# Attention scores from two parts in float32r in place of three parts in bfloat16

**Profile.** The page is one execution under the profiler, slowest core; times in us unless marked ns, Lnnn a source line. Parts: engine busy times, 40 slices in busy tenths (PEclk is TensorE's granted clock), DMA queues, the critical chain, the costliest instruction groups (busy, mean ns, idle before and its releaser), DMA issues.

```text
span 1209.0 us, 18605 instructions
## 1 busy us (share of the span) xinstructions
PE 925.8 (77%) x5720; PEld 534.2 (44%) x5720; DVE 858.5 (71%) x2094; ACT 719.5 (60%) x1308; POOL 556.3 (46%) x556
## 2 busy tenths in 40 slices
PE   1455798988779895888779895888779895988763
PEld 1333354544445453544445453544445453544332
DVE  5223887889569974889569974889559974877824
ACT  4143768666557675666557675576557675666510
POOL 2745723573168515673168514674068614250220
PEclk9857999999989998999989998999989998999955
DMA  2105413440143213330143212440143212430000
GB/s 38 33 6 137 99 29 84 95 91 1 45 99 93 53 29 80 89 90 0 44 106 80 58 29 71 97 90 0 44 98 87 59 25 72 96 89 1 14 8 21
DMA packets 73301, 71.92 MB, mean 59 GB/s; under 512 B 44075, under 2 KB 65048, under 8 KB 73240
## 3 DMA queue, kind: packets, MB, share of 16 engines
q1 hardware_dynamic: 68344, 68.23, 23.8%
q0 software_dynamic: 4896, 3.05, 1.7%
HBM read 9.65 MB, written 4.97 MB: 12 GB/s over the span
## 4 chain that ended last, share of the span: by engine, by line
PE 26%; DVE 21%; POOL 20%; issue 19%; SPq 6%; ACT 4%; DMA 2%; DVEq 1%; POOLq 0%; ACTq 0%
DVE negmax L1074 12%; PE slot L1542 9%; POOL rows_flat L552 7%; SPq L397 6%; PE o_acc L1555 5%; PE slot L1439 4%; PE slot L1432 3%; ACT e_flat L858 3%; POOL rows_flat L563 2%; POOL qparts L606 2%; DVE qparts L1143 2%; PE slot L1426 2%; PE slot L1590 2%; DMA ks<-kparts 1%; DVE s_txt L1086 1%
## 5 line engine op out<-in xcount | busy, mean ns | idle before, releaser
L1074 DVE TENSOR_REDUCE negmax<-slot 123x1 f32<-123x861 f32 x448 | 467.2, 1048 | 204.6 <-PE slot L1542 185.9
L858 ACT ACTIVATE e_flat<-slot,negmax 123x861 f32<-123x861 f32 x448 | 437.0, 976 | 289.0 <-DVE negmax L1074 286.2
L1542 PE MATMUL slot<-ks,qs 128*123 128x512 bf16 (+1 forms) x1792 | 415.4, 361 | 141.2 <-ACT e_flat L858 125.2
L1542 PEld LDWEIGHTS slot<-ks,qs 128*123 128x123 bf16 x1792 | 224.1, 139 | 325.2 <-ACT e_flat L858 196.6
L1555 PE MATMUL o_acc<-e_flat,vs 123*32 123x349 f32 (+1 forms) x1792 | 188.8, 538 | 5.5 <-DVE vs L1102 4.8
L552 POOL DMA_INDIRECT rows_flat<-in_L_txt_tables,ids_now x153 | 158.3, 1035 | 62.7 <-issue 62.7
L631 POOL PARTITION_ALL_REDUCE edge<-edge x8 | 3.0, 377 | 225.3 <-issue 225.3
L1555 PEld LDWEIGHTS o_acc<-e_flat,vs 123*32 123x32 f32 x1792 | 47.7, 110 | 109.6 <-issue 97.0
L858 ACT ACTIVATION_READ_ACCUMULATOR e_flat<-slot,negmax 123x1 f32 x448 | 87.1, 194 | 0.0
L715 ACT ACTIVATE kparts<-rest_k 128x861 bf16<-128x861 f32 x32 | 29.4, 920 | 70.9 <-POOL rest_k L366 68.7
L1432 PE MATMUL slot<-nT,wqkv 96*128 96x349 f32 (+1 forms) x128 | 56.5, 568 | 16.4 <-ACT e_flat L858 15.4
(11 more groups left out here) (217 smaller groups left out, 1382.7 us busy)
## 6 DMA issues: line engine op xcount, KB each, us to landing
qs<-qparts SPq DMA_DIRECT2D x256, 107.6 KB
ks<-kparts SPq DMA_DIRECT2D x256, 107.6 KB
patches<-in_x SPq DMA_DIRECT2D x120, 49.0 KB
out<-o_c SPq DMA_DIRECT2D x16, 196.0 KB
rows_flat<-in_L_txt_tables,ids_now POOLq DMA_INDIRECT x153
out<-o_c SPq DMA_DIRECT2D x8, 215.2 KB
e_flat<-in_L_attn_W_qkv SPq DMA_DIRECT2D x1, 192.0 KB
h_all<-text SPq DMA_DIRECT2D x8, 19.2 KB
```

The costliest lines, as they stand in the source:

```text
L858: j.drain(act.activation(e[:, s % 2, h, :, :], j.tile[0:P, 0:NU].rearrange("p (t q) -> p t q", t=T), ACT.Exp, bias=negmax[:, s % 2, h:h + ...
L1074: dve.tensor_reduce(out=negmax[:, s % 2, h:h + 1], in_=j.tile[0:P, 0:NU], axis=AX.X, op=ALU.max, negate=True).then_inc(negmax_ready, 1)
L1542: ins = pe.matmul(j.tile[0:P, a:z], qs[g][:, h, r, t * P:(t + 1) * P], ks[g][:, h, r, a:z], start=(r == 0), stop=(r == 1))
```

**Timings so far.**

| what | value |
|---|---|
| time, median of 3 runs | 1224.69 us (1212.27 to 1225.1) |
| span of the profiled execution | 1209.0 us |
| PE busy (matmul) | 925.8 us, 77% |
| DVE busy | 858.5 us, 71% |
| ACT busy | 719.5 us, 60% |
| POOL busy | 556.3 us, 46% |
| DMA moved | 71.92 MB, of which 107.6 KB in each of the issues to `qs` and `ks` |
| chain that ended last, by engine | PE 26%, DVE 21%, POOL 20%, issue 19%, SP queue 6%, ACT 4% |

**Computes.**

```python
q, k, v = (to_heads(q), to_heads(k), to_heads(v))
gate = jax.nn.sigmoid(to_heads(x @ W_gate.T + b_gate))
scores = jnp.einsum('bhid,bhjd->bhij', q, k) * D ** (-0.5)
attn = jax.nn.softmax(scores, axis=-1)
out = jnp.einsum('bhij,bhid->bhjd', attn, v) * gate
```

**Change tried.** q and k are split into two parts. ScalarE copies the upper part straight from the projection's slot into a float32r tile (`hi`), and VectorE subtracts it from the slot into `lo`, which frees the slot. No float32 copy is made, and no third part. DMAs place the two parts in the four blocks (q: upper, upper, lower, lower; k: upper, lower, upper, lower), with the same number of bytes as before. The scores are one round of float32r matmuls over 862 columns (one of zeros added) instead of two rounds of bfloat16 over 861. `hz` has tiles of its own, and the masks lie in `hi` and `lo`. Hunks that only drop semaphores or adjust counts are left out.

```diff
         uT = sb("uT", [KP, NU])
         nT = sb("nT", [KP, NU])
 
-        qparts = sb("qparts", [128, 3, NU], BF16)
-        kparts = sb("kparts", [128, 3, NU], BF16)
-        rest = {k: sb(f"rest_{k}", [128, NU]) for k in "qk"}
-        qs = [sb(f"qs{g}", [128, HQ, 2, NU], BF16) for g in range(2)]
-        ks = [sb(f"ks{g}", [128, HQ, 2, NU], BF16) for g in range(2)]
+        hi = {k: sb(f"hi_{k}", [128, NU + 1], F32R) for k in "qk"}
+        lo = {k: sb(f"lo_{k}", [128, NU + 1]) for k in "qk"}
+        qs = [sb(f"qs{g}", [128, HQ, NU], F32R) for g in range(2)]
+        ks = [sb(f"ks{g}", [128, HQ, NU + 1], F32R) for g in range(2)]
         v = [sb(f"v{g}", [P, T, HQ * DH]) for g in range(2)]
         gate = [sb(f"gate{g}", [128, NU]) for g in range(2)]
         e_flat = sb("e_flat", [128, 2 * HQ * NU])
...
         w_tok = sb("w_tok", [P, T])
 
 
-        less = [(qparts, kparts)[t // 3][0:P, t % 3, :] for t in range(T - 1)] + [sb("less_last", [P, NU], BF16)[:, :]]
+        less = [(hi["q"], lo["q"], hi["k"], lo["k"])[t // 2][0:P, :].bitcast(BF16)[:, (t % 2) * (NU + 1):(t % 2) * (NU + 1) + NU]
+                for t in range(T)]
         above_cnt = sb("above_cnt", [P, T])
         cand = sb("cand", [P, T])
         edge = sb("edge", [P, 2])
...
         ties = sb("ties", [P, 2])
         limit = sb("limit", [P, 3])
         take = sb("take", [P, 3, T])
-        hz = [rest[k] for k in "qk"]
+        hz = [sb(f"hz{g}", [128, NU]) for g in range(2)]
         hT = [pn_flat[:, 0:NU], rows_flat[:, 0:NU]]
         ys = sb("ys", [P, T, D])
         o_c = [sb(f"o_c{c}", [P, T, D]) for c in range(3)]
...
             load_w(wh[D:D + 1, :], one(p["L0_ffn_b1"]))
             assert count == [NTW, NW], count
 
-            def place(g, side, h, r):
-
-                parts, dst = ((qparts, qs[g]), (kparts, ks[g]))[side]
-                i, j = PARTS[r][0][side], PARTS[r][1][side]
-                src = parts[DH * h:DH * h + DH, i:j + 1:max(j - i, 1), :] if j > i else \
-                    parts[DH * h:DH * h + DH, i:i + 1, :].to_broadcast([DH, 2, NU])
-                load(dst[DH * r:DH * r + DH, h, :, :], src, placed[h])
-
-            def place_quad(g, turn):
-
-
-                for ready, side, r in ((q_top_ready, 0, 0), (k_top_ready, 1, 2), (q_mid_ready, 0, 1), (k_mid_ready, 1, 3)):
-                    sp.wait_ge(ready, turn + 1)
+            def word(a):
+                return a.bitcast(F32)
+
+            def place(g, name, h, part, rows_):
+
+                dst = {"q": qs, "k": ks}[name][g]
+                for r in rows_:
+                    load(word(dst[DH * r:DH * r + DH, h, 0:NU]), word(part[name][DH * h:DH * h + DH, 0:NU]), placed[h])
+
+            def place_quad(body, b, g, turn):
+
+                for name, rows_ in (("q", (0, 1)), ("k", (0, 2))):
+                    sp.wait_ge(hi_ready[name], turn + 1)
                     for h in range(HQ):
-                        place(g, side, h, r)
-                sp.wait_ge(q_parts_ready, turn + 1)
-                sp.wait_ge(k_parts_ready, turn + 1)
-                for h in range(HQ):
-                    for side, r in ((0, 2), (0, 3), (1, 0), (1, 1)):
-                        place(g, side, h, r)
+                        place(g, name, h, hi, rows_)
+                for name, rows_ in (("q", (2, 3)), ("k", (1, 3))):
+                    Job(body, f"{name}{g}", b).wait_drained(sp)
+                    for h in range(HQ):
+                        place(g, name, h, lo, rows_)
 
             def place_text(b):
                 sp.wait_ge(text_ready, b + 1)
...
                 pool.tensor_tensor(h_all[:, b, :, :], h_all[:, b, :, :],
                                    bf_rep[0:P, :].unsqueeze(1).to_broadcast([P, T, D]), ALU.add).then_inc(hub_ready, 1)
 
-            def low_part(parts, k, mid_ready, parts_ready, turn):
-
-                pool.wait_ge(mid_ready, turn + 1)
-                pool.tensor_tensor(parts[:, 2, :], rest[k][:, :], parts[:, 1, :], ALU.subtract).then_inc(parts_ready, 1)
-
-            def low_parts(turn):
-                low_part(qparts, "q", q_mid_ready, q_parts_ready, turn)
-                low_part(kparts, "k", k_mid_ready, k_parts_ready, turn)
-
             def make_base(b):
 
                 pool.wait_ge(w_ready, b + 1)
...
                     make_base(b - 1)
                 if nxt:
                     sum_text(b + 1)
-                low_part(qparts, "q", q_mid_ready, q_parts_ready, 2 * b + 1)
-                low_part(kparts, "k", k_mid_ready, k_parts_ready, 2 * b + 1)
                 if nxt:
                     finish_norm("y", b + 1, y2, PI, y_normed)
                     patch_scales(b + 2)
...
                     find_edge(b - 1)
                 if nxt:
                     make_hub(b + 1)
-                    low_part(qparts, "q", q_mid_ready, q_parts_ready, 2 * b + 2)
-                    rests(pool, "k", 2 * b + 2)
-                    low_part(kparts, "k", k_mid_ready, k_parts_ready, 2 * b + 2)
                     gather(b + 2, range(0, NS // 2))
                 if prev:
                     finish(body, b, b - 1, 0)
...
                 j.wait_drained(act)
                 act.sem_inc(embedded[name[1]])
 
-            def evict_query_key(body, b, k, g, turn):
-
-                j = Job(body, f"{k}{g}", b)
-                j.wait_filled(act)
+            def high_part(body, b, k, g, turn):
+
+                Job(body, f"{k}{g}", b).wait_filled(act)
 
                 wait_placed(act, turn)
-                if g == 0:
-
-                    wait(act, gelu_ready, 2 * b)
-                j.drain(copy(rest[k][:, :], j.tile[:, 0:NU]))
-
-            def top_part(body, b, k, g):
-
-                Job(body, f"{k}{g}", b).wait_drained(act)
-                parts, ready = {"q": (qparts, q_top_ready), "k": (kparts, k_top_ready)}[k]
-                copy(parts[:, 0, :], rest[k][:, :]).then_inc(ready, 1)
-
-            def mid_part(k, turn):
-
-                parts, rest_ready, ready = {"q": (qparts, q_rest_ready, q_mid_ready),
-                                            "k": (kparts, k_rest_ready, k_mid_ready)}[k]
-                act.wait_ge(rest_ready, turn + 1)
-                copy(parts[:, 1, :], rest[k][:, :]).then_inc(ready, 1)
+                copy(hi[k][:, 0:NU], Job(body, f"{k}{g}", b).tile[:, 0:NU]).then_inc(hi_ready[k], 1)
 
             def evict_values(body, b, g):
 
...
                 j = Job(body, f"C{3 + g}", c)
                 j.wait_filled(act)
 
-                act.wait_ge((q_parts_ready, k_parts_ready)[g], turn)
+                wait(act, gelu_ready, START + turn)
                 j.drain(copy(hz[g][:, :], j.tile[:, 0:NU]))
 
             def gelu_tanh(b, g):
...
                 evict_patches("prologue", "A2", 0, 1)
                 evict("prologue", "A8", 0, uT[0:D, :], D, P)
                 evict("prologue", "A9", 0, nT[0:D, :], D, P)
-                evict_query_key("prologue", 0, "q", 0, 0)
-                top_part("prologue", 0, "q", 0)
-                evict_query_key("prologue", 0, "k", 0, 0)
-                mid_part("q", 0)
-                top_part("prologue", 0, "k", 0)
-                mid_part("k", 0)
+                high_part("prologue", 0, "q", 0, 0)
+                high_part("prologue", 0, "k", 0, 0)
                 evict_values("prologue", 0, 0)
                 evict_embedded("prologue", "A3", 0)
 
...
                             if at == (8, 2):
                                 evict_counts(body, b)
                         if at == (0, 2):
-                            evict_query_key(body, b, "q", 1, 2 * b + 1)
-                        if at == (0, 3):
-                            top_part(body, b, "q", 1)
+                            high_part(body, b, "q", 1, 2 * b + 1)
                         if at == (1, 0):
-                            evict_query_key(body, b, "k", 1, 2 * b + 1)
-                            top_part(body, b, "k", 1)
-                        if at == (2, 1):
-                            mid_part("q", 2 * b + 1)
-                        if at == (2, 2):
-                            mid_part("k", 2 * b + 1)
+                            high_part(body, b, "k", 1, 2 * b + 1)
                         if at == (6, 2):
                             gates(body, b, 0)
                         if at == (7, 0):
...
                             if at == (8, 2):
                                 evict(body, "A9", b, nT[0:D, :], D, P)
                             if at == (9, 0):
-                                evict_query_key(body, b, "q", 0, 2 * b + 2)
+                                high_part(body, b, "q", 0, 2 * b + 2)
                             if at == (9, 2):
-                                evict_query_key(body, b, "k", 0, 2 * b + 2)
-                                top_part(body, b, "q", 0)
-                                top_part(body, b, "k", 0)
+                                high_part(body, b, "k", 0, 2 * b + 2)
```

(60 more changed lines are left out.)

1 line of the change is left out of this document (removed).

**Estimate beforehand.** The prediction took VectorE as busiest in the middle of a batch (27.5 of 30 us) and TensorE later (23.7 of 25). Its terms summed as 1225 - 70 - 45 + 20 = 1130 us, range 1085 to 1180.

**Outcome.** The edit cost 0.8% of the run time.

The changed kernel takes 1229.72 us, median of 10 runs (1225.56 to 1234.28), against 1221.69 us before (10 runs, 1212.27 to 1230.13) on the same chip: a ratio of 1.008, 95% interval 1.0043 to 1.0117. The forecast was 1130 us. The change makes the kernel a little slower. Where runs of one kernel lie over 1.5% apart, the ratios in this document compare only the faster ones, so a ratio need not be the quotient of the medians beside it.

A forecast was written before the change was run, and what follows sets the result against it.

The forecast's parts named there:

- The term of 20 us for the new waits: VectorE's queue, four times a batch, waits for ScalarE's exponential and upper copy (about 0.92 us): 20 us lost over 32 waits.
- The 70 us for the wait for GpSimd: ScalarE's wait for GpSimd's subtraction on rest_k, once a batch, 68.7 us on the page, goes: about 70 us won.
- The 45 us for the smaller scores: One score pass leaves two matmuls a head, about 208 us less busy TensorE, little on the path: 45 us won.
- The strongest way to the other side: Score matmuls: float32r runs at plain float32's rate, 376 us more TensorE, about 1430 us; slower by over 1%: chance 0.07.

**Why the prediction was wrong.**

The forecast was 1130 us, in three terms: 70 us won by taking away a wait for GpSimd, 45 us won on TensorE by halving the score matmuls, and 20 us lost to new waits on VectorE. Measured were 1229.72 us against 1221.69, a ratio of 1.008 (1.0043 to 1.0117).

**The main cause: the float32 copy was what freed the slot.** Before, ScalarE's copy of 0.88 us emptied the PSUM slot of a q or k projection, and everything after it worked on SBUF. The change drops that copy, so the slot is taken, and VectorE's queue stopped, until ScalarE has made the upper part and VectorE has subtracted it. With that copy put back, and VectorE's subtractions, now reading it, at the later places that this allows, the changed kernel took 1149.6 us in place of 1229.72: a ratio to the kernel before of 0.9508 (0.9404 to 0.9612). The saved copies are 32 x 0.88 = 28 us of ScalarE, which had time to spare (55% busy); the cost of saving them is about 70 us by the two ratios (1.008 - 0.951 = 0.057, of 1215 us), or 52 to 87 us by the ends of their intervals. The copy and the later places weren't tried apart, so how the 70 us divide between them isn't shown.

**The term of 20 us for the new waits was the first step that failed.** It comes to some 0.6 us for each of 32 subtractions, less than the upper copy's 0.9 us that it named itself. The profile shows 79.5 us of idle time before the subtractions (43.3 for k, 36.2 for q), 2.5 us each: an exponential and the upper copy follow one another on ScalarE before VectorE may go on. What stands behind the subtraction in the same queue is late too: the gated output, for which TensorE waits 15.6 us in all, and the next maximum, which was ready. The forecast said in words that the slot stays taken through the subtraction, but gave it no price of its own. Moving the subtraction alone doesn't avoid it: one head later in the queue, its waits fell to 11.5 us, but TensorE then waited 37.1 us for the slots, and the kernel took 1222.06 us, a ratio of 1.002 (0.998 to 1.006). With every round of score matmuls issued twice as well, the faster two of four runs took 1213 us, where the doubled scores alone took 1242.73 us, and the doubled scores with the copy put back 1161.01. So at a higher clock the later place wins part of the loss back, but far from all of it.

These rows of the changed kernel's timeline (start us, duration us, engine, line) show a maximum held up in this way, at a batch's start:

```profile
499.02 1.43 PE L1484 MATMUL slot<-ks,qs 128*123 128x512 f32 x2
...
501.48 1.06 DVE L1018 TENSOR_TENSOR lo_q<-slot,hi_q 128x861 f32<-128x861 f32 x1 [1.92 <-ACT hi_q L683]
...
502.45 1.05 DVE L1009 TENSOR_REDUCE negmax<-slot 123x1 f32<-123x861 f32 x1
```

The Trainium skill, "TensorE: Matmul & The Clock Gate", in its section on the array's architecture, states that ScalarE and VectorE take their queues strictly in order. The trace agrees: TensorE has written scores by 500.45 us (499.02 + 1.43), and their maximum starts at 502.45 us, behind the subtraction of 501.48 us that itself waited 1.92 us.

**The 70 us for the wait for GpSimd were about right.** The stretch with that wait, which six batches have, fell from 20.4 to 6.9 us, which is 13.5 us a batch and 81 us in all. With the copy put back most of the gain reaches the end: a batch takes 127.9 us in place of 136.4, and the whole kernel 1149.6 us against 1211.94 on the same chip, 62 us less.

**The 45 us for the smaller scores came to nothing; this is the second step that failed.** The forecast took 208 us off TensorE, half of the scores. But at the full clock a tile's two float32r matmuls end in 0.65 us where the four in bfloat16 take 0.95, which is 134 us over 448 tiles; and as the granted clock fell from 0.926 to 0.831, the scores took 320.1 us in place of 415.4, only 95 less. In the kernel before the change, with one of its two score rounds left out and nothing else altered, the clock fell in the same way, to 0.835, the products with the values took 233.7 in place of 188.8 us, and the time stayed: a ratio of 0.9985 (0.9943 to 1.0027). In the steps 1 to 5 of a batch VectorE is the busiest (41.88 of 45.7 us before). With the one round left out these steps took 47.9 to 51.3 us at clocks of 0.77 to 0.86 in three batches, and the late stretch from step 6 to step 9 took 27.54 us at 0.99 in place of 28.93 at 1.00. The forecast took TensorE's busy share in that late stretch (23.73 of 25 us) for a bound, where 3.8 us less of busy TensorE (23.30 in place of 27.13) gave 1.4 us, and it counted on all other matmuls to keep their duration.

**The clock makes it worse, but isn't the first cause.** At a batch's start in the changed kernel TensorE was busy for 0.65 to 1.30 of the 4 us before the output projection, then was granted 0.50, and this projection took 6.05 us in place of 3.19, in all of the batches 1 to 7. It is the stall that goes with this, and not the missing score columns by themselves: in the kernel before the change with one score round left out the projection took 3.19 to 3.22 us in all seven, and so it did with the copy put back, while in the changed kernel with each round of scores issued twice it took 4.77 to 6.04. At this one place the halved clock lengthens seven batches by 2.86 us each, 20 us of work on TensorE; by this estimate a part of the 70 us comes by way of the clock, and how large a part in time isn't shown. The mean clock over the whole kernel doesn't decide: with the scores doubled, which brought it back to 0.893, the changed kernel took 1242.73 us, and with the copy put back it took 1149.6 us at 0.86 and, with the scores doubled too, 1161.01 us at 0.931.

**The strongest way to the other side didn't happen.** It was that float32r runs at the rate of plain float32 and the kernel takes about 1430 us, a time that the prediction doesn't add up from its 376 us of extra TensorE work. A score tile in float32r isn't that slow: two matmuls of 862 columns together end in 0.65 us at the full clock, where four in bfloat16 take 0.95 and four float32 instructions of a projection 1.6.

What stays open: with the copy back the stretch from step 12 to 13 still takes 12.0 us in place of 9.6, at clocks of 0.77 to 0.85 over the batch's start. The clock alone isn't it, as with the scores doubled too it takes 12.5 us at 0.86 to 0.94. Which part of the change it is wasn't tried.

**What to carry to other kernels.**

A copy out of PSUM that looks superfluous may be what releases the buffer: before it is dropped, count how long the buffer is then held, over how many engines, and who asks for it next; a cheap copy on an engine with idle time can be the better buy, as 28 us of ScalarE were here. A wait for another engine at the head of an in-order queue costs not only itself but all that stands behind it, and placing it later only helps when nothing else is held meanwhile. And matmul work taken from a TensorE that isn't the bound may come back as a lower granted clock: look at the duration of the matmuls that were not changed.

**What was not expected of the hardware.**

- With half of the score columns gone TensorE's busy time rose, from 925.8 us to 934.4 with the float32r round; in the kernel before, with one bfloat16 round left out, it fell only to 870.9. The mean granted clock was 0.926 and 0.831, and an instruction of the products with the values went from 538 to 656 ns.
- A float32r matmul moves its columns about as fast as a bfloat16 one: with the round doubled, a tile's four matmuls end in 1.05 us and two in 0.65, so 862 more columns cost 0.40 us, 0.46 ns a column; a tile's four bfloat16 matmuls end in 0.95 us and two in 0.58, so 861 more columns cost 0.37 us, 0.43 ns a column. Its weight load is longer: 185 ns median, against 136 ns in bfloat16.
- With the copy put back, doubling all score matmuls made TensorE 86 us busier and the kernel only 11 us longer (1149.6 to 1161.01 us, not clear of noise), while the clock rose from 0.86 to 0.931.
- Behind a stall at a batch's start (TensorE busy for 0.65 to 1.30 of 4 us) the clock was halved and the output projection took 6.05 us in place of 3.19, in seven batches of seven.
